# Half of a drain's weighted sums as matmuls with diagonal matrices

### Which function is being tuned?

```python
# x: 2048 rows of 128 numbers (4 x 512 x 128)
x = x + layernorm(attention_block(layernorm(x)))     # 16 heads, relative position bias
# mixture of experts with 8 experts, the best 2 for each row, and a shared one
xf = layernorm(x) * ln_scale + ln_bias
p = softmax(xf @ gate_w.T)
w = the two largest of p, over (their sum + EPS)
out = swiglu(xf, shared)
for e in range(8):
    out = out + w[:, e] * swiglu(xf, expert e)
x = x + layernorm(out)
```

### What was edited?

ScalarE builds, for each of the eight odd tiles and each of the two choices, a 128x128 f32 matrix with that tile's weights on its diagonal, by scaling the identity. For an odd tile TensorE accumulates three f32 matmuls in a PSUM bank: diagonal 0 times `acc0`, diagonal 1 times `acc1`, identity times `ysh`. VectorE keeps the sums of the even tiles, and reads the odd ones for its statistics from PSUM. ScalarE's normalisation reads odd tiles from PSUM too. The matrices lie in `x0b`, which is no longer in use.

```diff
+        diag = x0b[:].rearrange("p (n c) x -> p n c x", c=2)
+        u_ps = bank + [pv_ps, m_ps]
...
                 ve.wait_ge(acc_in[n], 32)
-                for t in tiles:
+                for t in tiles[::2]:
                     summed(ve.scalar_tensor_tensor(out=u_sb[:, t], in0=accS[:, 0, t], scalar=wn[:, 0, t:t + 1], in1=ysh[:, t],
                                                    op0=ALU.mult, op1=ALU.add))
                 ve.wait_ge(s_sum_done, sums[0])
-                for t in tiles:
+                for t in tiles[::2]:
                     summed(ve.scalar_tensor_tensor(out=u_sb[:, t], in0=accS[:, 1, t], scalar=wn[:, 1, t:t + 1], in1=u_sb[:, t],
                                                    op0=ALU.mult, op1=ALU.add))
                 ve.wait_ge(s_sum_done, sums[0])
                 settle(ve)
-                for t in tiles:
+                for t in tiles[::2]:
                     ve.bn_stats(st6[:, t, :], u_sb[:, t]).then_inc(s_fin_bn, 1)
+                for t in tiles[1::2]:
+                    ve.wait_ge(s_u_mm, t // 2 + 1)
+                    ve.bn_stats(st6[:, t, :], u_ps[t // 2][:, 0:D]).then_inc(s_fin_bn, 1)
...
             ac.activation(em[:], mshw[:], ACT.Exp).then_inc(s_w_exp, 1)
+            ac.wait_ge(s_w_chain, 6)
+            for t in range(1, NT, 2):
+                for c in range(2):
+                    ac.activation(diag[:, t // 2, c], ident_s[:], ACT.Identity, scale=wn[:, c, t:t + 1]).then_inc(s_diag, 1)
             for n, (t0, t1) in enumerate(FINAL):
                 ac.wait_ge(s_fin_nb, n + 1)
                 for t in range(t0, t1):
-                    ac.activation(u_sb[:, t], u_sb[:, t], ACT.Identity, scale=rs4[:, t:t + 1], bias=nb4[:, t:t + 1]).then_inc(s_fin_u, 1)
+                    ac.activation(u_sb[:, t], u_ps[t // 2][:, 0:D] if t % 2 else u_sb[:, t], ACT.Identity, scale=rs4[:, t:t + 1], bias=nb4[:, t:t + 1]).then_inc(s_fin_u, 1)
...
+            pe.wait_ge(s_y_done, NT + NB)
+            for n, (t0, t1) in enumerate(FINAL):
+                pe.wait_ge(acc_in[n], 32)
+                for t in range(t0 + 1, t1, 2):
+                    pe.wait_ge(s_diag, t + 1)
+                    for c in range(2):
+                        pe.matmul(u_ps[t // 2][:, 0:D], diag[:, t // 2, c], accS[:, c, t], start=(c == 0), stop=False)
+                    pe.matmul(u_ps[t // 2][:, 0:D], ident_s[:], ysh[:, t], start=False, stop=True).then_inc(s_u_mm, 1)
```

More of the change, by code:

```diff
@@ L304, in build @@
         s_sum_done = sem("sum_done")
+        s_diag = sem("diag")
+        s_u_mm = sem("u_mm")
         s_fin_bn = sem("fin_bn")
```

### What did one profiled run look like?

One profiled execution on the slowest core, in us unless ns is written; L12 is line 12 of the kernel. 1 busy time (PEld: TensorE's weight loads), 2 busy tenths in 40 slices (PEclk: granted clock), 3 DMA queues, 4 the chain that ended last, 5 costly groups with the idle time before them and its releaser, 6 DMA issues.

```text
span 415.9 us, 7671 instructions
## 1 busy us (share of the span) xinstructions
PE 322.7 (78%) x1995; PEld 142.1 (34%) x1995; DVE 314.4 (76%) x769; ACT 247.6 (60%) x506; POOL 207.3 (50%) x337
## 2 busy tenths in 40 slices
PE   5498669888898888888898888867888999996000
PEld 1232111112222222222222222346667777774000
DVE  3779783678988999999989983253888888786591
ACT  2445332767787777877777779942445555554041
POOL 5274000011366366776666758884840555556153
PEclk9869787999999999999989999965899999998555
DMA  7579794438584572845638162663212322221712
GB/s 174 104 203 169 219 283 103 100 64 242 109 210 86 103 175 60 218 92 105 177 77 203 44 189 58 184 187 95 66 44 54 90 78 78 81 70 44 202 31 71
DMA packets 119897, 51.37 MB, mean 124 GB/s; under 512 B 81936, under 2 KB 112912, under 8 KB 119856
## 3 DMA queue, kind: packets, MB, share of 16 engines
q1 hardware_dynamic: 116048, 45.88, 46.0%
q0 software_dynamic: 2272, 4.67, 3.4%
q10 hardware_dynamic: 1536, 0.34, 0.5%
HBM read 23.97 MB, written 26.76 MB: 122 GB/s over the span
## 4 chain that ended last, share of the span: by engine, by line
PE 42%; DVE 28%; issue 13%; POOL 5%; ACT 4%; DMA 4%; SPq 2%; POOLq 0%; DVEq 0%; ACTq 0%
DVE nmx L888 15%; PE pv_ps L1476 9%; PE pair L1539 6%; PE pair L1381 4%; PE pair L1425 4%; PE pair L1527 3%; DVE arena L910 3%; PE pair L1518 3%; PE pair L1520 3%; PE pair L1519 3%; PE m_ps L1308 2%; DMA arena<-biasF 1%; DVE arena L1047 1%; POOL xsD L612 1%; DMA stK<-stack 1%
## 5 line engine op out<-in xcount | busy, mean ns | idle before, releaser
L888 DVE TENSOR_REDUCE nmx<-pair 128x2 f32<-128x1024 f32 x128 | 154.7, 1217 | 32.2 <-PE pair L1381 31.6
L1213 ACT ACTIVATE arena<-pair 128x1024 f32<-128x1024 f32 x86 | 86.4, 1020 | 34.4 <-PE pair L1425 33.4
L1425 PE MATMUL pair<-stQ,stK 50*128 50x512 bf16 x256 | 51.1, 396 | 16.8 <-DVE nmx L888 14.7
L1381 PE MATMUL pair<-stK,stQ 48*128 48x512 bf16 x256 | 52.5, 406 | 10.3 <-DMA stK<-stack 6.9
L700 POOL DMA_INDIRECT accD<-yb,goal x39 | 37.4, 960 | 39.7 <-DVE goal L985 37.8
L1213 ACT ACTIVATE E_late<-pair 128x1024 f32<-128x1024 f32 x42 | 42.3, 1020 | 12.0 <-PE pair L1425 11.6
L1476 PE MATMUL pv_ps<-arena,vap 128*16 128x512 f32 x344 | 46.1, 608 | 0.0
L931 DVE TENSOR_TENSOR hb<-sl,pair 128x256 f32<-128x256 f32 x55 | 23.1, 421 | 25.9 <-ACT sl L1223 23.9
L1223 ACT ACTIVATE sl<-pair 128x256 f32<-128x256 f32 x55 | 21.2, 385 | 33.0 <-PE pair L1520 32.8
L1381 PEld LDWEIGHTS pair<-stK,stQ 48*128 48x128 bf16 x256 | 12.6, 94 | 76.6 <-issue 35.2
L612 POOL DMA_INDIRECT xsD<-arena,dest x32 | 35.3, 1104 | 6.1 <-issue 6.1
(11 more groups left out here) (211 smaller groups left out, 645.6 us busy)
## 6 DMA issues: line engine op xcount, KB each, us to landing
xsD<-zero SPq DMA_DIRECT2D x8, 1032.0 KB, 7.4
arena<-biasF SPq DMA_DIRECT2D x16, 262.0 KB, 5.6
attD<-arena SPq DMA_DIRECT2D x16, 256.0 KB, 2.1
arena<-in_wexp SPq DMA_DIRECT2D x9, 384.0 KB, 4.2
stQ<-stack SPq DMA_DIRECT2D x32, 96.0 KB, 3.2
stK<-stack SPq DMA_DIRECT2D x32, 96.0 KB, 3.4
xg<-xsD SPq DMA_DIRECT2D x39, 64.5 KB
stack<-parts SPq DMA_DIRECT2D x6, 384.0 KB, 3.4
```

What stands on the lines that cost most here:

```text
L888: ve.tensor_reduce(nmx[:, t % 2, jj, :, qt], pair[score_pair(k)][:], AX.X, ALU.max, negate=True).then_inc(s_s_max, 1)
L1213: ac.activation(E[n % 6], pair[scoreT_pair(k)][:], ACT.Exp).then_inc(s_e_done, 1)
L1381: mm = pe.matmul(bank[2 * score_pair(k) + half], columns(stQ[t % 4], half, jj, STACK)[:, P * qt:P * qt + P], columns(stK[t % 4], half, jj, ...
L1425: mm = pe.matmul(bank[2 * scoreT_pair(k) + half], columns(stK[t % 4], half, jj, KROWS)[:, P * kt:P * kt + P], columns(stQ[t % 4], half, jj ...
```

### What were the times without the change?

| what | value |
|---|---|
| median of three runs | 416.23 us |
| profiled execution, its own time | 417.72 us |
| its span in the trace | 415.9 us |
| busy share: TensorE, VectorE, ScalarE, GpSimd | 78%, 76%, 60%, 50% |
| granted TensorE clock in the last slices of the page | 0.5 of full speed |
| last TensorE work before the end | 380.94 us |
| first weighted sum of the drain | 389.17 us |
| weights `wn` written by VectorE | 382.78 us |

### What was expected?

VectorE's in-order chain was taken to bound the drain, with GpSimd behind it; of 4.5 us less work about 0.5 us would reach the end, up to 1 more possible, giving 415.3 us, range 413.7 to 416.7.

### Faster or slower?

New time over old: 0.9914, so faster.

The changed kernel takes 412.7 us (median of 7 runs, 412.03 to 414.17), the kernel before 416.23 us (7 runs, 414.59 to 418.07). The ratio is 0.9914 with a 95% interval of 0.989 to 0.9938: faster by 0.6 to 1.1%.

What follows compares the result with a forecast made beforehand.

Steps and rivals of the forecast that it cites:

- The last two groups give nothing, as GpSimd binds there.: Drain after the third group's statistics: GpSimd's powers and adds take about 5.2 us, so VectorE's 1.1 us saving is lost.
- The diagonals fit into ScalarE's idle time.: Before the gathered rows land: ScalarE builds the diagonals in its idle time; no size was given.
- An f32 matmul of 128x128 at the half clock takes 0.66 us, so the first group ends 1.3 us later than before.: First group: three matmuls per odd tile take 2 us, so it ends near 394.3 us instead of 393.0.
- TensorE catches up once its clock is granted in full.: Drain: grant rises after some 5 us of work, TensorE catching up after tile 5; otherwise the end is about 0.8 us later.
- The meeting of a round of sums with GpSimd's add was kept in the sum, and its end allowed only as an extra.: Drain: one round of sums loses 1 us beside GpSimd's add (2.15 us); up to 1 us more gain if that goes.
- A group of four takes 2.9 us with half of its sums.: Second and third groups: 2.9 us each instead of 3.8, with third group's statistics at 401.1 us instead of 401.65.

### Why the gain was larger than forecast

The drain works on five groups of 4, 4, 4, 2 and 2 tiles; its length is taken here from the first weighted sum to the last power on GpSimd. The main cause of the measured 3.5 us is that VectorE's chain is shorter in the second and third tile groups, where the statistics of the third group are reached 3.1 us sooner after the first sum of the drain (9.30 us instead of 12.40). Two things make it up, each shown by a run or a trace. VectorE issues half of the sums, worth about 1.04 us a group in these two (from one group's statistics to the next it is 2.77 us instead of 3.82). And the third group's second round of sums no longer meets GpSimd's add: it took 2.15 us instead of 1.14, and cutting that add to one column, and nothing else, in the old kernel brought the round back to 1.14 us and the drain from 17.89 to 16.87 us. With odd tiles on TensorE in the first three groups alone the drain is 3.09 us shorter than before; in the last two groups alone 0.14 us.

Point by point:

- **The last two groups give nothing, as GpSimd binds there.** Right. From the third group's last statistics instruction to the last power it was 5.49 us and is 5.35. With GpSimd's two adds in that stretch cut to one column it is 4.73 us in the old kernel and 3.69 us in the changed one, so the VectorE time saved there exists and is hidden. Whether GpSimd's own order or VectorE's small `tensor_scalar` into `ve`, which ends with the add, holds the power is not shown; the add sets the end of both.
- **The diagonals fit into ScalarE's idle time.** Right: 4.78 us, done at 386.03 us, and the first work on the rows starts at 386.99.
- **An f32 matmul of 128x128 at the half clock takes 0.66 us, so the first group ends 1.3 us later than before.** This is a step that failed, by size. It is 0.44 us at the half clock and 0.22 at the full one. The 0.66 us was twice 0.33 us, the distance between two matmul starts in the attention stage at the full clock, the first of which had just followed other work. The weight loads of the same two matmuls start 0.22 us apart, which is the pace of the changed drain at the same clock:

```profile
252.88 0.30 PEld L1444 LDWEIGHTS m_ps<-att,woc 128*128 128x128 f32 x2 [0.24 <-issue]
253.10 0.30 PEld L1445 LDWEIGHTS m_ps<-ident_s,x0b 128*128 128x128 f32 x2
```

  TensorE delivered tiles 1 and 3 in 2.9 us instead of the 4 us assumed, and the first group took 3.75 us, the same as before (3.76). VectorE waits 0.94 us for TensorE in it, and what that costs depends on the transfers. With the odd tiles' sums left out altogether the first group's statistics come 1.04 us sooner, but the third group's only 0.49 us sooner (8.81 us instead of 9.30), as VectorE then waits 0.46 us for the second group's rows; in the changed kernel's trace those rows are there early enough that it would not have waited. The mis-sized pace is worth 1.3 us of the error.
- **TensorE catches up once its clock is granted in full.** Right: TensorE works from 386.99 us on, the granted clock is 0.50 up to 391 us, 0.94 in the microsecond after and 1.00 at 393, and from tile 5 on nothing waits for TensorE. The Trainium skill, "TensorE: Matmul & The Clock Gate", Part 1, says that the granted clock follows how busy TensorE has been of late; the trace agrees, with those numbers.
- **The meeting of a round of sums with GpSimd's add was kept in the sum, and its end allowed only as an extra.** This is the other step that failed. The add waits for the power of the second group; with shorter rounds it starts at 395.04 us, when VectorE's sums of the third group (the second round runs from 394.25 to 394.86) are over and it is at `bn_stats`. Two of these under the add take 0.48 us, no more than elsewhere. This step is worth 1.0 us of the error: the second round took 2.15 us beside the add and takes 1.14 with the add cut to one column. The Trainium skill, "SBUF — State Buffer", section "Who interferes with whom", says that a VectorE instruction with two SBUF inputs contends with a GpSimd instruction that reads SBUF, and one with at most one SBUF input, outside the 2-port modes, does not. The traces agree, with 2.15 against 1.14 us for the sums and, under the add, 0.28 us for `bn_stats` from SBUF and 0.48 us for two from PSUM, as elsewhere.
- **A group of four takes 2.9 us with half of its sums.** It takes 2.78, worth 0.25 us for two groups.

The forecast put the third group's statistics 0.55 us earlier; 0.55 + 1.3 + 1.0 + 0.25 is 3.1 us, which is what the trace has. That GpSimd binds at the end was seen; the pace of the f32 matmuls was set too slow and the meeting with the add was kept, and the range was too narrow for a drain in which either of them moves the end by a microsecond.

### What carries over to other kernels?

Before pricing work for an idle TensorE, read a matmul's pace from a run of like matmuls or from the starts of its weight loads, not from one gap between two starts, and at the clock granted in that stretch. Where two engines run in step, place their instructions against each other after the change: here an add of 1.37 us beside two-input sums cost 1.01 us, beside `bn_stats` nothing, and a shift of 1 us decides which it meets. When the next engine's in-order work is already the longer in a stretch (here 5.49 us against the 4.73 that are left without the two adds), only what is saved ahead of that stretch counts; cutting the suspected instruction in both kernels shows how much is hidden.

### What did the runs show of the hardware that was not expected?

- A `tensor_scalar` on two columns (128x2) takes 1.15 us instead of 0.17 while GpSimd's add runs: it starts at 397.96 and ends at 399.11, as the add ends at 399.09. With the add cut to one column it takes 0.17 us. `bn_stats` beside the add that starts at 395.04 is not slowed (0.28 us, and 0.48 for two).
- The granted clock of TensorE rose from 0.50 (386.99 to 391 us) to 1.00 (393 to 394) within this drain, on f32 matmuls with a weight load for each, and a tile's three matmuls went from 1.3 to 0.67 us.
